# 512 rows of an embedding lookup fetched one by one by SyncE, their numbers in registers

## The edit

The last field of the last group (the last chunk, 512 rows) is no longer gathered by GpSimd. Its row numbers are stored to DRAM; SyncE loads 32 of them at a time into registers and issues one DMA of 256 bytes for each row. There are 16 such batches: two for each of tables 2 to 8, one of them between the two parts of the table's load, and two at the end. The planner counts fewer gathers for the last group and leaves four chunks late.

```diff
+    BATCH = 32
+    BATCHES = T4 * P // BATCH
+    LAST_FIELD = GATHERED - 1
...
-        last_gather = (tg * T4 + T4 - 1) * GATHERED + PAIRS[pair][-1] + 1
+        last_gather = (tg * T4 + T4 - 1) * GATHERED + PAIRS[pair][-1] + 1 - (T4 - 1) * (tg == LAST_TG)
...
-        here = taken < len(CHUNKS) and allowed and FIRST_STEP + STEP * j + ADD * taken >= ISSUED + GATHER * last_gather + LANDS
+        here = taken < len(CHUNKS) - BANKS and allowed and FIRST_STEP + STEP * j + ADD * taken >= ISSUED + GATHER * last_gather + LANDS
...
+        fetched = spread[:, 0, :, :].rearrange("p t j -> p (t j)").bitcast(f32)
...
+        FIRST_BLOCKS = 16
...
+            registers = [sp.alloc_register(f"row{n}") for n in range(BATCH)]
+
+            def fetch_rows(batch):
+                sp.load(registers, index_dram[0:1, batch * BATCH:(batch + 1) * BATCH])
+                for n in range(BATCH):
+                    p, t4 = divmod(batch * BATCH + n, T4)
+                    row = sp.snap(registers[n], min_val=0, max_val=F * CARD - 1)
+                    sp.dma_start(fetched[p:p + 1, t4 * D:(t4 + 1) * D], rows_v[bass.ds(row, 1), :])\
+                      .then_inc(rows_fetched[batch // 2], DMA)
...
+            sp.wait_ge(index_ready, 2)
+            sp.dma_start(index_dram.rearrange("o (p t) -> (o p) t", t=T4),
+                         row_index[:, :, LAST_FIELD].rearrange("p (t g) -> p g t", g=TGS)[:, LAST_TG, :],
+                         allow_slow_non_contiguous=True).then_inc(index_stored, DMA)
+            sp.wait_ge(index_stored, DMA)
             for s in range(2, LOOKED_UP):
                 sp.wait_ge(key_ready, s * BANKS)
                 load_rows(s)
                 sp.wait_ge(last_columns_ready, s - 1)
                 load_ends(s - 1)
                 sp.wait_ge(tableT_ready, (s - 1) * GROUPS)
-                load_table(s)
+                load_blocks(s, 0, FIRST_BLOCKS, table_loaded[s % 2])
+                fetch_rows(2 * (s - 2))
+                load_rest(s, FIRST_BLOCKS)
                 sp.wait_ge(picked_ready, (s - 1) * BANKS)
                 load_h(s)
+                fetch_rows(2 * (s - 2) + 1)
             sp.wait_ge(last_columns_ready, LOOKED_UP - 1)
             load_ends(LOOKED_UP - 1)
+            for batch in range(2 * (LOOKED_UP - 2), BATCHES):
+                fetch_rows(batch)
...
-                    for f in range(GATHERED):
+                    for f in range(GATHERED - (tg == LAST_TG)):
...
-                dve.wait_ge(gathered[tg % BUFFERS][pair], fill(T4 * len(fields) * (tg // BUFFERS + 1)))
+                if n == len(CHUNKS) - 1:
+                    for of_two_batches in rows_fetched:
+                        dve.wait_ge(of_two_batches, fill(2 * BATCH))
+                else:
+                    dve.wait_ge(gathered[tg % BUFFERS][pair], fill(T4 * len(fields) * (tg // BUFFERS + 1)))
...
+                if n == len(CHUNKS) - 1:
+                    rows = fetched.rearrange("p (e n) -> p e n", e=1)
```

More of the change, by code:

```diff
@@ L45, in embedding_mlp_kernel @@
     TURNED = 3
+    BATCH = 32
+    BATCHES = T4 * P // BATCH
+    LAST_FIELD = GATHERED - 1
     PAIRS = [range(f, min(f + 2, GATHERED)) for f in range(0, GATHERED, 2)]
+    assert PAIRS[-1] == range(LAST_FIELD, GATHERED)
     CHUNKS = [(tg, pair) for tg in range(TGS) for pair in range(len(PAIRS))]
@@ L99, in embedding_mlp_kernel @@
     out_v = out.rearrange("(q j t tg) o -> t j q (tg o)", q=QS, j=SUB, t=T4)
+    index_dram = nc.dram_tensor("index_dram", [1, P * T4], i32, kind="Internal").ap()
     digits_dram = nc.dram_tensor("digits_dram", [LOOKED_UP, 2, BANKS * 2 * BANK], f16, kind="Internal").ap()
@@ L220, in embedding_mlp_kernel @@
         key_ready = sem("key_ready")
+        index_stored = sem("index_stored")
+        rows_fetched = [sem(f"rows_fetched{k}") for k in range(BATCHES // 2)]
         last_columns_ready = sem("last_columns_ready")
@@ L272, in load_blocks, with load_rest @@
                   .then_inc(loaded, DMA)
-            def load_table(s, first=0):
+            def load_rest(s, first):
                 rows = tables[GATHERED + s]
@@ L319, in _ @@
             sp.wait_ge(rest_zeroed, 1)
-            load_table(0, EARLY[1] * GROUP_BLOCKS)
-            load_table(1)
+            load_rest(0, EARLY[1] * GROUP_BLOCKS)
+            load_rest(1, 0)
             sp.wait_ge(digits_stored, DMA)
@@ L567, in turn_table @@
                 elif g == 0 or (s == 0 and g == EARLY[1]):
-                    dve.wait_ge(table_loaded[s % 2], fill(TABLE_LOADS * (s // 2 + 1)))
+                    dve.wait_ge(table_loaded[s % 2], fill(TABLE_LOADS + (TABLE_LOADS + 1) * (s // 2)))
                 if j >= TURNED_TABLES:
```

## The program it belongs to

```python
dense_out = maximum(dense_x @ w1 + b1, 0) @ w2 + b2
emb = tables[f, sparse_x[:, f]] for each of the 26 fields      # 2048 x 26 x 64
interaction = concatenate([emb.reshape(2048, 1664), dense_out], axis=1)
logits = maximum(interaction @ tw1 + tb1, 0) @ tw2 + tb2
out = sigmoid(logits)                                           # 2048 x 1
```

## The kernel as it stood

| | before |
|---|---|
| median of three (lowest, highest) | 372.02 us (370.37, 372.86) |
| profiled execution: its own time, its span | 370.71 us, 368.9 us |
| mean granted TensorE clock | 0.984 |
| TensorE matmuls busy | 355.4 us, 96% |
| VectorE busy | 266.9 us, 72% |
| GpSimd busy, of it gathers | 272.0 us, 268.7 us (272 of 988 ns) |
| chain that ended last: TensorE's share | 90% |
| pick (L613) and sum (L619), mean of one | 741 ns, 685 ns |

### Profiler output for the unedited kernel

One profiled execution on the slowest core, in us unless ns is written; L12 is line 12 of the kernel. 1 busy time (PEld: TensorE's weight loads), 2 busy tenths in 40 slices (PEclk: granted clock), 3 DMA queues, 4 the chain that ended last, 5 costly groups with the idle time before them and its releaser, 6 DMA issues.

```text
span 368.9 us, 6175 instructions
## 1 busy us (share of the span) xinstructions
PE 355.4 (96%) x2166; PEld 309.6 (84%) x2166; DVE 266.9 (72%) x648; ACT 247.1 (67%) x245; POOL 272.0 (74%) x286
## 2 busy tenths in 40 slices
PE   1899999999999999999999999999999999999996
PEld 1687788888888888888888888888888888888895
DVE  8767467677877687768876877688668867886481
ACT  1869667875977587757875777578757875787300
POOL 6777777777777777777777777777777777777750
PEclk9999999999999999999999999999999999999985
DMA  8899999828942894389527962797369633232320
GB/s 209 61 283 297 250 167 296 226 27 222 324 80 25 212 329 85 24 178 328 119 28 161 320 143 27 149 295 182 28 137 328 159 56 26 26 28 28 25 22 3
DMA packets 60330, 54.51 MB, mean 148 GB/s; under 512 B 20236, under 2 KB 54924, under 8 KB 59276
## 3 DMA queue, kind: packets, MB, share of 16 engines
q1 hardware_dynamic: 48828, 45.03, 42.1%
q0 software_dynamic: 8704, 8.93, 23.4%
q10 hardware_dynamic: 2768, 0.16, 0.5%
HBM read 53.94 MB, written 0.16 MB: 147 GB/s over the span
## 4 chain that ended last, share of the span: by engine, by line
PE 90%; SPq 4%; DMA 2%; ACT 1%; DVE 1%; issue 1%; ACTq 0%
PE looked_ps L775 53%; PE projected_ps L758 25%; PE hidden_ps L798 6%; PE last_ps L798 3%; DMA table_end<-in_L_rec_tables 2%; PE looked_ps L787 2%; SPq L262 1%; PE hidden_ps L833 1%; ACT onehot L399 1%; SPq L312 1%; SPq L310 0%; DVE tableT L577 0%; PE last_ps L833 0%; SPq L270 0%; SPq L313 0%
## 5 line engine op out<-in xcount | busy, mean ns | idle before, releaser
L378 POOL DMA_INDIRECT emb<-in_L_rec_tables,row_index x272 | 268.7, 988 | 83.8 <-issue 82.6
L399 ACT ACTIVATE onehot<-key,bias 128x2048 fp32r<-128x2048 f16 (+1 forms) x111 | 216.8, 1956 | 44.0 <-PE looked_ps L775 44.0
L775 PE MATMUL looked_ps<-onehot,parts 128*128 128x512 f32 x864 | 226.6, 404 | 0.0
L775 PEld LDWEIGHTS looked_ps<-onehot,parts 128*128 128x128 f32 x864 | 155.2, 190 | 28.9 <-DVE picked_sum L613 0.9
L758 PEld LDWEIGHTS projected_ps<-w_bd,tableT 128*128 128x128 f32 (+1 forms) x936 | 117.3, 188 | 17.8 <-issue 10.7
L758 PE MATMUL projected_ps<-w_bd,tableT 128*128 128x64 f32 (+1 forms) x936 | 117.3, 269 | 8.7 <-DVE tableT L577 8.2
L577 DVE STREAM_TRANSPOSE tableT<-table 128x512 f32<-128x512 f32 x108 | 76.0, 704 | 2.2 <-DMA table_end<-in_L_rec_tables 1.8
L582 DVE COPY own<-projected_ps 128x128 f32<-128x128 f32 x108 | 29.8, 276 | 44.9 <-PE projected_ps L758 44.7
L426 ACT ACTIVATE parts<-diff 128x128 fp32r<-128x128 f32 x99 | 29.4, 297 | 30.3 <-DVE diff L587 17.7
L602 DVE TENSOR_TENSOR parts<-diff,parts 128x128 fp32r<-128x128 f32 x99 | 28.7, 290 | 19.5 <-ACT parts L426 16.8
L587 DVE TENSOR_TENSOR diff<-own 128x128 f32<-128x128 f32 x99 | 28.9, 292 | 3.1
(11 more groups left out here) (99 smaller groups left out, 77.0 us busy)
## 6 DMA issues: line engine op xcount, KB each, us to landing
table<-in_L_rec_tables SPq DMA_DIRECT2D x8, 3072.0 KB
row_bc<-digits_dram SPq DMA_DIRECT2D x8, 1024.0 KB, 5.0
h_bc<-digits_dram SPq DMA_DIRECT2D x9, 512.0 KB, 8.8
emb<-in_L_rec_tables,row_index POOLq DMA_INDIRECT x272, 4.7
e_bc<-digits_dram SPq DMA_DIRECT2D x18, 128.0 KB, 6.5
table<-in_L_rec_tables SPq DMA_DIRECT2D x1, 1536.0 KB
table<-in_L_rec_tables SPq DMA_DIRECT2D x1, 1024.0 KB, 7.5
table<-in_L_rec_tables SPq DMA_DIRECT2D x1, 512.0 KB, 4.2
```

The costliest lines, as they stand in the source:

```text
L378: pool.indirect_dma_start(out=emb[:, tg % BUFFERS, f, t4 * D:(t4 + 1) * D], out_offset=None, in_=rows_v, in_offset=bass.IndirectOffsetOnAx ...
L399: act.activation(onehot[:, j % SLOTS, cols], key[:, s % 2, cols], ACT.Sigmoid, bias=bias[:, g:g + 1], scale=STEEP).then_inc(made, 1)
L775: last = pe.matmul(looked_ps[q][:, :], parts[:, j % SLOTS, part, :], onehot[:, j % SLOTS, q * BANK:(q + 1) * BANK], start=g == 0 and part ...
```

## Measured

Slower: a run takes 14.3% more time than it did.

The changed kernel takes 424.21 us (median of four runs, 422.57 to 428.58) where the kernel before takes 371.64 us (median of four as well): a ratio of 1.143, 95% interval 1.133 to 1.154. It is slower by 52.6 us. The profiled execution has a span of 420.9 us, against 368.9.

A forecast was written before the change was run, and what follows sets the result against it. The prediction took TensorE, 96% busy, to bound the kernel. It added 1.7 us for a later last look-up and 1.0 us for an earlier clock fall to 372.0, giving 374.7 us, 8 times in 10 between 370.5 and 393.

The forecast's parts named there:

- The step that failed: SyncE's loop: 64 rows, about 22 us, and two register loads fit into a 36.9 us period with some 13 us used.
- the two register loads: SyncE's loop, each table: two register loads listed beside the 64 rows, with no time given for them.
- The rows: SyncE's loop: a small transfer takes about 0.31 us to issue, 0.35 with the gap; 64 rows about 22 us.
- The rest: SyncE's loop before the change: some 13 us used per period, most of it held up behind the table's transfer (9.36 us).
- The slack: Table loads: a table has some 15 us of slack before TensorE would wait for it.
- The rival named in advance: SyncE's loop: rows take 0.5 us, a table 45 to 50, lag outgrows slack: about 405 us; over 1% slower had 0.42.
- The tail: Behind the last look-up: VectorE's chain of four picks, sums and turns stays; 1.7 us and 1.0 us are added.
- 1.7 us for 16 matmuls moved ahead of that look-up: Kernel's end: two late chunks now run ahead of the last look-up, which ends 1.7 us later.
- 1.0 us for an earlier fall of the clock: Tail: with less work TensorE's granted clock falls to half nearer the tail's start, put at 1 us.
- The gain that the prediction thought unlikely: Tail: the clock holds through it, giving back up to 4 us; faster by over 1% had 0.08.
- rows that arrive earlier were worth nothing: Whole kernel: TensorE is 96% busy, so earlier rows are worth something only in the tail behind the last look-up.
- Taking four gathers from GpSimd: GpSimd: it loses 4 of 272 gathers; no gain in time was put on this.

## Review

### Why the prediction was wrong

The prediction was 374.7 us, within 370.5 to 393; measured were 424.21 us. The main cause: SyncE, which also issues the table loads, needs 44.9 us for a pass of its loop (one table, 64 rows, two register loads), and TensorE uses a table up in 37.4 us. Each of tables 2 to 8 therefore comes late: the load of the last one began 57.3 us later than before, and the kernel lost 52.6 us. VectorE, which turns the tables for TensorE, waited 62.8 us for these seven, and not at all before.

**The step that failed** is the sum of SyncE's time, "That just fits, and a table has some 15 us of slack", and in it the two register loads, which were named without a price. The sum took 22 us for 64 rows and added 13 us that SyncE used before. Measured:

| one pass of SyncE | predicted us | measured us |
|---|---|---|
| 64 rows | 22 | 27.2 |
| two loads of 32 registers | no price | 12.5 |
| the rest | 13 | 5.4 |
| sum | 35, to fit into 36.9 | 45.1 |

- The rows: 0.35 us was the pace of small transfers with fixed addresses. A row whose address comes from a register took 0.425 us; with the 512 numbers fixed in the program it took 0.297. Fixed row numbers, without the register loads, gave 379.56 us.
- The register loads: this term decided it. With one load in all instead of 16 and all 512 transfers kept, the pass fell to 36.5 us, in which SyncE waited for nothing, and the kernel to 385.35 us: without the loads the sum does just fit. The pass fell by less than the 12.5 us of the loads, as the first 32 rows were then held up behind the table's transfer (18.34 instead of 13.67 us). With the numbers loaded 16 at a time it took 431.17 us, so a load costs mostly by the number. Where the rows were cut to 64 and the loads raised to 64, the pass was 43.2 us and the kernel took 416.78 us: it is SyncE's time and not the transfers that make tables late. Of a load, the Trainium skill, Runtime: NRT & Kernel Launch, section Instruction fetch mechanics, says about 200 ns for each register, in bulk too; an estimate from that page is 12.8 us for two loads of 32. The trace has 12.5 us for the pass above, but 3.55 us, 0.11 us a register, for a load of 32 in the run with 64 loads, where a single row stands between it and the load before.
- The rest: before, most of it was the 9.36 us for which an end piece of the table was held up behind the table's blocks; with rows and loads between them the end piece took 0.57 us.
- The slack: a pass that is too long by 7.5 us is too long every time, so slack pays once and not seven times. Here it didn't even cover the first pass, ahead of which SyncE also waited 7.8 us for the store of the row numbers: VectorE waited at each of the seven tables, 6.9 to 11.5 us.

**The rival named in advance** was the right one: a row with its address arithmetic too dear, SyncE at 45 to 50 us for each table, lag past the slack, 405 us. The pass took 44.9 us. But it put all of the excess on the rows (0.5 us, measured 0.425), where the loads held most of it, so that its pass came out about right by luck. Its time was 19 us short: it let the slack absorb the first lag, and table 2 was already late. TensorE was idle for 31.7 us more, and its busy time was longer by 20.3 us, as the granted clock dipped around the stalls; this is no second cause, as SyncE waited for other engines for only 0.4 us in its loop.

**The tail** behind the last look-up was right in its mechanism and nearly in size: 1.7 us for 16 matmuls moved ahead of that look-up and 1.0 us for an earlier fall of the clock, 2.7 in all. With neither rows nor loads in the kernel, it took 376.79 us with the last group's chunks at their new places and 372.17 us with them at the old ones, 4.6 us. Of the 4.1 us between the spans of the two traces, 1.0 us stood before the first moved chunk and isn't explained by the places; 1.8 us came with the moved matmuls, and the tail was 1.2 us longer. The gain that the prediction thought unlikely, a clock that holds through the tail, did not come.

**What held:** rows that arrive earlier were worth nothing, since no wait of TensorE before ended on a gather. Taking four gathers from GpSimd bought no time that any run shows: with rows and loads left out and the chunks at their old places, the kernel took 372.17 us.

### What to carry to other kernels

Before an engine's queue gets a new task, write its whole pass as a sum with a price for every term, and compare it with the pace at which its other results are used; a term without a price is where the sum fails. A queue that looks idle has only its idle time to give, and an excess in a loop is paid at every turn. Work moved ahead of a tail that has room to hide it makes the kernel longer, even if its data is ready.

### What the runs showed of the hardware

- A load of 32 registers from DRAM held SyncE for about 4 to 8.4 us behind table or digit transfers in the changed kernel, and for 3.55 us with one row between it and another load, where 64 loads were made. One of 16 took 2.0 to 2.7 us with 16 rows ahead of it, and 2.2 to 6.4 us behind table or digit transfers.
- A 256-byte transfer takes SyncE 0.297 us with a fixed address and 0.425 us with one from a register.
- Small transfers issued right behind a 2 MB one are held up: 32 rows took 18.3 us there, the same number elsewhere 13.5. With a register load of 6.29 us between the 2 MB and the rows, the rows took 13.67 us: load and rows were 1.6 us longer than the rows alone.
- With the chunks at their new places (neither rows nor loads), TensorE was busy for 0.91 of 2.00 us behind the last look-up, and its granted clock fell from 1.00 to 0.50 (2.4 to 1.2 GHz) about 1.6 us after VectorE's first pick. With the 16 matmuls there, it fell about 4 us after it, though TensorE was busy for 1.88 and 2.00 us of the two stretches of 2 us up to the fall and through it. The Trainium skill, TensorE: Matmul & The Clock Gate, section What's actually happening, has the throttled state as the default that activity releases. The earlier fall with the emptier engine agrees with it; a full busy row in the profile did not keep the clock up.
